# Graph attention on edges: 24 key tiles inside the edge loop instead of 16, one-hots on ScalarE, two banks of turned weights

**Profiler page.** One profiled execution on the slowest core, in us unless ns is written; L12 is line 12 of the kernel. 1 busy time (PEld: TensorE's weight loads), 2 busy tenths in 40 slices (PEclk: granted clock), 3 DMA queues, 4 the chain that ended last, 5 costly groups with the idle time before them and its releaser, 6 DMA issues. The chain is left out here.

```text
span 2798.0 us, 37387 instructions
## 1 busy us (share of the span) xinstructions
PE 2384.3 (85%) x11976; PEld 1861.3 (67%) x11976; DVE 1750.5 (63%) x3247; ACT 994.8 (36%) x1922; POOL 1186.6 (42%) x1145
## 2 busy tenths in 40 slices
PE   0888559999998998899989996999999838888887
PEld 0676436666666666666668885787777726666665
DVE  5565348787878778777833233678887724545453
ACT  1433111222222222121223332544444327666665
POOL 1333277777777777777400000002222224444434
PEclk9999879999999999999999998999999959999999
DMA  7677478888888888888544533234444447777776
GB/s 262 213 253 247 157 235 262 257 266 256 258 252 258 248 253 257 259 251 253 171 146 162 161 130 125 76 118 171 158 171 157 159 147 163 151 165 152 154 146 104
DMA packets 243814, 544.64 MB, mean 195 GB/s; under 512 B 47087, under 2 KB 54383, under 8 KB 243636
## 3 DMA queue, kind: packets, MB, share of 16 engines
q0 software_dynamic: 103312, 316.04, 41.3%
q1 hardware_dynamic: 140324, 226.40, 24.1%
HBM read 351.22 MB, written 191.25 MB: 194 GB/s over the span
## 5 line engine op out<-in xcount | busy, mean ns | idle before, releaser
L779 POOL DMA_INDIRECT ea_rows<-vtab,ea_ix x784 | 759.2, 968 | 267.2 <-issue 226.3
L1078 PE MATMUL ea_pn<-ea_rows,ea_hot 128*97 128x264 f32 x1568 | 497.8, 400 | 80.3 <-DVE ea_rows L853 74.6
L1079 PE MATMUL ea_px<-ea_rows,ea_hot 128*97 128x264 f32 x1568 | 489.5, 395 | 0.0
L853 DVE TENSOR_TENSOR ea_rows<-ea_rows,ea_pb 128x2048 f32<-128x2048 f32 x196 | 445.9, 2275 | 1.7
L1078 PEld LDWEIGHTS ea_pn<-ea_rows,ea_hot 128*97 128x97 f32 x1568 | 253.3, 168 | 180.7 <-DVE ea_rows L853 97.1
L2243 POOL DMA_INDIRECT out_dram<-ex_y,ex_to x128 | 210.9, 1648 | 304.0 <-DVE ex_y L2344 275.2
L1079 PEld LDWEIGHTS ea_px<-ea_rows,ea_hot 128*97 128x97 f32 x1568 | 264.1, 168 | 97.6 <-issue 8.8
L975 ACT ACTIVATE ea_sums<-ea_pn 97x264 f32<-97x264 f32 x196 | 76.1, 388 | 664.0 <-PE ea_px L1079 664.0
L1776 POOL DMA_INDIRECT xe<-qr_x,qr_at x98 | 98.7, 1007 | 445.5 <-DVE qr_at L2016 418.0
L514 PE MATMUL pn_pV<-c_wval,pn_xT 128*128 128x264 f32 x784 | 199.7, 412 | 33.5 <-ACT pn_xT L357 33.5
L2377 PE MATMUL ex_ph<-ex_xTs,ex_w1s 128*128 128x512 f32 x768 | 194.5, 403 | 15.7 <-DVE ex_y L2344 14.2
(11 more groups left out here) (347 smaller groups left out, 4011.4 us busy)
## 6 DMA issues: line engine op xcount, KB each, us to landing
acc<-ea_sums SPq DMA_DIRECT2D x196, 198.0 KB
xe<-ks_blank POOLq DMA_DIRECT2D x8, 4144.0 KB
ex_x<-xe SPq DMA_DIRECT2D x32, 1036.0 KB
acc<-pn_blank SPq DMA_DIRECT2D x7, 1848.0 KB
qr_ac<-acc SPq DMA_DIRECT2D x49, 264.0 KB
vtab<-pn_v SPq DMA_DIRECT2D x49, 260.0 KB, 3.5
pn_x<-in_x SPq DMA_DIRECT2D x49, 256.0 KB, 6.9
xnT<-pn_xT SPq DMA_DIRECT2D x49, 256.0 KB, 2.1
```

What stands on the lines that cost most here:

```text
L779: pool.indirect_dma_start(out=rows[:, q, t, 0:VW], out_offset=None, in_=dram["vtab"], in_offset=bass.IndirectOffsetOnAxis(ap=ix[:, q, t:t ...
L853: nc.vector.tensor_tensor(part, part, bc(weight.unsqueeze(3), [P, GT, H, HF]), ALU.mult).then_inc(scaled, 1)
L1078: nc.tensor.matmul(pn[g % 2][0:WR + 1, 0:VH], hot[:, g % 2, s, :], rows[:, q, t, 0:VH], start=(s == 0), stop=(s == GT - 1))
L1079: last = nc.tensor.matmul(px[g % 2][0:WR + 1, 0:VH], hot[:, g % 2, s, :], rows[:, q, t, VH:AW], start=(s == 0), stop=(s == GT - 1))
```

**Old kernel.**

| what | value |
|---|---|
| median of 3 runs | 2798.48 us |
| profiled execution | 2799.75 us, span 2798.0 us |
| TensorE (PE) busy | 2384.3 us, 85% |
| VectorE (DVE) busy | 1750.5 us, 63% |
| ScalarE (ACT) busy | 994.8 us, 36% |
| GpSimd (POOL) busy | 1186.6 us, 42% |
| row gathers of the edge loop (L779) | 784, 759.2 us busy, 267.2 us idle before them |

**Task.**

```python
xn = _layernorm(x)
# graph attention (8 heads of 64)
e = el[src] + er[dst]; e = jnp.where(e >= 0, e, 0.2 * e)
e_max = segment_max(e, dst); exp_e = exp(e - e_max[dst])
a = exp_e / maximum(segment_sum(exp_e, dst)[dst], 1e-16)
rst = segment_sum(feat_v[src] * a[:, :, None], dst)
# linear attention: sums over all nodes of the key side
K_phi = feature_map(xn @ Wk, omega_k); V = xn @ Wv
KV = einsum('bhsm,bhsd->bhmd', K_phi, V); K_ones = K_phi.sum(axis=2)
```

**Patch.**

- `NKEY` 24 instead of 16; a key tile takes eight groups (`KS = 2 * BG`), starting at group 1; its steps stand closer together.
- The one-hots are made by ScalarE, as relu(1 - (rank - place)^2), two groups ahead, from places in SBUF instead of PSUM.
- The turned weights alternate between two PSUM banks; `returned` runs after group 2 instead of ahead of group 3.
- Indices are loaded six batches ahead on semaphores of their own; the stops of the scans stay three ahead.
- `key_sums` has 25 tiles; a merge takes 12 tiles with some steps paired; a blanking transfer goes out every third tile instead of every fourth.

```diff
-NKEY = 16
+RI = 2 * RS
+NKEY = 24
...
-        pb = psum(ctx, nc, "ea_pb")
+        pb = [psum(ctx, nc, f"ea_pb{i}") for i in range(2)]
...
-        KS = 3 * BG
+        KS = 2 * BG
...
-            i, p = divmod(n, KS)
-            return (i, p) if i < NKEY else (None, None)
+            i, p = divmod(n - 1, KS)
+            return (i, p + 1) if 0 <= i < NKEY else (None, None)
...
             def index(b):
-                q, u = b % RS, b // RS
-                if u:
-                    sp.wait_ge(gathered[q], u * GS)
+                if b >= RI:
+                    sp.wait_ge(gathered[(b - RI) % RS], ((b - RI) // RS + 1) * GS)
+                sp.dma_start(ix[:, b % RI, :], dram["src_em"][b]).then_inc(ix_loaded[b % RI], 16)
+
+            def stops(b):
+                q = b % RS
+                if b >= RS:
                     sp.wait_ge(scanned, b - RS + 1)
-                sp.dma_start(ix[:, q, :], dram["src_em"][b]).then_inc(ix_loaded[q], 16)
-                sp.dma_start(pen[:, q, :], ...).then_inc(ix_loaded[q], 16)
+                sp.dma_start(pen[:, q, :], ...).then_inc(pen_loaded[q], 16)
...
             def scale(b, g):
...
-                if n >= 2:
-                    dve.wait_ge(grouped, n - 1)
-                nc.vector.tensor_tensor(hot[:, g % 2, :, :], bc(colp[:, 0:WR + 1].unsqueeze(1), [P, GT, WR + 1]),
-                                        bc(C["rank"][:, n * GT:(n + 1) * GT].unsqueeze(2), [P, GT, WR + 1]),
-                                        ALU.is_equal).then_inc(hotted, 1)
...
             def keys(n):                # VectorE
-                if p == 5:
+                if p == 4:
                     key_norms(i)
-                if p == 8:
+                if p == 6:
                     key_argue(i)
-                if p == 9 and i + 1 < NKEY:
+                if p == 7 and i + 1 < NKEY:
                     key_split(i + 1)
...
+            def hit(n):                 # ScalarE
+                for s in range(GT):
+                    last = nc.scalar.activation(hot[:, n % 2, s, :], places[:, :], ACT.Square, scale=-1.0,
+                                                bias=C["rank"][:, n * GT + s:n * GT + s + 1])
+                last.then_inc(squared, 1)
+                act.wait_ge(squared, n + 1)
+                nc.scalar.activation(hot[:, n % 2, :, :], hot[:, n % 2, :, :], ACT.Relu, scale=-1.0, bias=1.0).then_inc(hotted, 1)
...
                     nc.scalar.activation(sums[0:WR + 1, g, VH:AW], px[g % 2][0:WR + 1, 0:VH], ACT.Copy).then_inc(evacuated, 1)
+                    if b * BG + g + 2 < NB * BG:
+                        hit(b * BG + g + 2)
...
                     pe.wait_ge(scaled, n + 1)
-                    if g == BG - 1 and more:
-                        returned(b + 1)
                     pe.wait_ge(hotted, n + 1)
...
+                    if g == 2 and more:
+                        returned(b + 1)
...
-        MERGE = 16
+        MERGE = 12
+        LINKS = ((0,), (1, 2), (3,), (4,), (5,), (6, 7), (8,), (9,), (10,), (11,), (12, 13), (14, 15))
...
-                if s % 4 == 1 and filled < EX:
+                if s % 3 == 1 and filled < EX:
```

More of the change, by code:

```diff
@@ L655, in edge_attention @@
         GS = BT * 16
-        ix = fixed(ctx, nc, "ea_ix", [P, RS, BT], I32)
+        ix = fixed(ctx, nc, "ea_ix", [P, RI, BT], I32)
         rows = fixed(ctx, nc, "ea_rows", [P, RS, BT, AW])
@@ L682, in edge_attention @@
         pz = psum(ctx, nc, "ea_pz")
-        pb = psum(ctx, nc, "ea_pb")
+        pb = [psum(ctx, nc, f"ea_pb{i}") for i in range(2)]
         pn = [psum(ctx, nc, f"ea_pn{i}") for i in range(2)]
         px = [psum(ctx, nc, f"ea_px{i}") for i in range(2)]
-        colp = psum(ctx, nc, "ea_colp")
         pk = psum(ctx, nc, "ea_pk")
-        ix_loaded = sems(ctx, nc, "ea", " ".join(f"ix{q}" for q in range(RS)))
+        places = fixed(ctx, nc, "ea_places", [P, WR + 1])
+        ix_loaded = sems(ctx, nc, "ea", " ".join(f"ix{q}" for q in range(RI)))
+        pen_loaded = sems(ctx, nc, "ea", " ".join(f"pen{q}" for q in range(RS)))
         gathered = sems(ctx, nc, "ea", " ".join(f"ga{q}" for q in range(RS)))
@@ L693, in edge_attention @@
         (added, scored, turned, ran, topped, scanned, weighted, back, extras, scaled, hotted, grouped,
-         evacuated, cols_copied) = sems(ctx, nc, "ea", "added scored turned ran topped scanned weighted back extras scaled hotted "
-                                                       "grouped evacuated colscopied")
+         evacuated, cols_copied, squared) = sems(ctx, nc, "ea", "added scored turned ran topped scanned weighted back extras scaled hotted "
+                                                       "grouped evacuated colscopied squared")
         first_loaded, numbered, placed, fetched, led, er_turned, going, er_spread, er_back, er_kept = sems(
@@ L720, in index @@
             def index(b):
-                q, u = b % RS, b // RS
-                if u:
-                    sp.wait_ge(gathered[q], u * GS)
+                if b >= RI:
[4 more added lines that the diff above has]
+                if b >= RS:
                     sp.wait_ge(scanned, b - RS + 1)
-                sp.dma_start(ix[:, q, :], dram["src_em"][b]).then_inc(ix_loaded[q], 16)
-                sp.dma_start(pen[:, q, :], bc(dram["pen"][b * BG:(b + 1) * BG, :].unsqueeze(1), [BG, H, GE + 1])).then_inc(ix_loaded[q], 16)
+                sp.dma_start(pen[:, q, :], bc(dram["pen"][b * BG:(b + 1) * BG, :].unsqueeze(1), [BG, H, GE + 1])).then_inc(pen_loaded[q], 16)
             def leads(k):
@@ L749, in key_row @@
                 sp.dma_start(kx[:, :, :], dram["xnT"][i]).then_inc(kx_loaded, 16)
+            for b in range(RI):
+                index(b)
             for b in range(RS):
-                index(b)
+                stops(b)
             key_row(0)
@@ L756, in _ @@
             for b in range(NB):
+                if b + RI < NB:
+                    index(b + RI)
                 if b + RS < NB:
-                    index(b + RS)
+                    stops(b + RS)
                 if b % 2 == 0 and b // 2 + 2 < NS:
                     leads(b // 2 + 2)
-                if b % 3 == 0 and b // 3 + 1 < NKEY:
-                    key_row(b // 3 + 1)
+                if b % 2 == 0 and b // 2 + 1 < NKEY:
+                    key_row(b // 2 + 1)
                 for g in range(BG):
@@ L771, in gather @@
                 q, u = b % RS, b // RS
-                pool.wait_ge(ix_loaded[q], u * 32 + 32)
+                pool.wait_ge(ix_loaded[b % RI], b // RI * 16 + 16)
                 for t in range(BT):
@@ L779, in gather @@
                     pool.indirect_dma_start(out=rows[:, q, t, 0:VW], out_offset=None, in_=dram["vtab"],
-                                            in_offset=bass.IndirectOffsetOnAxis(ap=ix[:, q, t:t + 1], axis=0)).then_inc(gathered[q], 16)
+                                            in_offset=bass.IndirectOffsetOnAxis(ap=ix[:, b % RI, t:t + 1], axis=0)).then_inc(gathered[q], 16)
             def lead_rows():
@@ L830, in scan @@
                 dve.wait_ge(turned, b + 1)
-                dve.wait_ge(ix_loaded[q], u * 32 + 32)
+                dve.wait_ge(pen_loaded[q], u * 16 + 16)
                 nc.vector.tensor_tensor_scan(run[:, :], pen[:, q, 0:GE], pz[0:GC, :], LOW, ALU.add, ALU.max).then_inc(ran, 1)
@@ L842, in extend @@
                 nc.vector.tensor_copy(rows[:, q, :, D:D + H].rearrange("p (g s) h -> p s g h", s=GT),
-                                      pb[:, 0:BT * H].rearrange("p (s g h) -> p s g h", s=GT, g=BG))
+                                      pb[b % 2][:, 0:BT * H].rearrange("p (s g h) -> p s g h", s=GT, g=BG))
                 nc.vector.tensor_tensor(rows[:, q, :, D + H:AW].rearrange("p (g s) h -> p s g h", s=GT),
-                                        pb[:, BT * H:2 * BT * H].rearrange("p (s g h) -> p s g h", s=GT, g=BG),
+                                        pb[b % 2][:, BT * H:2 * BT * H].rearrange("p (s g h) -> p s g h", s=GT, g=BG),
                                         bc(C["first"][:, b * BT:(b + 1) * BT].rearrange("p (g s) -> p s g", s=GT).unsqueeze(3),
@@ L849, in scale @@
             def scale(b, g):
-                q, n = b % RS, b * BG + g
+                q = b % RS
                 part = rows[:, q, g * GT:(g + 1) * GT, 0:D].rearrange("p s (h f) -> p s h f", f=HF)
-                weight = pb[:, 0:BT * H].rearrange("p (s g h) -> p s g h", s=GT, g=BG)[:, :, g, :]
+                weight = pb[b % 2][:, 0:BT * H].rearrange("p (s g h) -> p s g h", s=GT, g=BG)[:, :, g, :]
                 nc.vector.tensor_tensor(part, part, bc(weight.unsqueeze(3), [P, GT, H, HF]),
                                         ALU.mult).then_inc(scaled, 1)
-                if n >= 2:
-                    dve.wait_ge(grouped, n - 1)
-                nc.vector.tensor_tensor(hot[:, g % 2, :, :], bc(colp[:, 0:WR + 1].unsqueeze(1), [P, GT, WR + 1]),
```

(63 more changed lines are left out.)

**Forecast.** GpSimd's gathers (20.1 us a batch) were the floor, with TensorE rising level to 20.0. From 2798 us, minus 65 for the key stage, plus 4 for merging and 15 for the loop, gave 2752 us, range 2722 to 2790.

**Outcome.** New time over old: 0.9956, so close to no change.

The changed kernel takes 2783.05 us against 2794.97 us (seven runs each): ratio 0.9956, 95% interval [0.994, 0.9973], 12 us less. The profiled execution has a span of 2781.3 us, 16.7 us less than before. The forecast of 46 us was right in direction and four times too large.

The account below looks back on a forecast made before the run.

Parts of the forecast that it names:

- The later stage, the row of key tiles behind the loop, loses 65 us: Key stage behind the edge loop: eight key tiles of 8.1 us TensorE time each move into the loop, saving 65 us.
- the paired merge steps cost 4 of them: Key stage: merge steps that now share a tile give back perhaps 4 us of the saving.
- both waits shrink: Edge loop, per 850 us: GpSimd's 25.8 us for stop and index loads and TensorE's 65 us for scaled rows get shorter.
- The loop grows by 15 us: Edge loop of 49 batches: a batch takes 20.8 us against 20.5, or 15 us over the loop.
- 0.8 us a batch: Edge loop: TensorE's remaining wait, for the running maximum between groups one and two and the drain of each key tile.
- ScalarE has room for the one-hots: Edge loop: ScalarE, busy 41 us of 200, can take over the one-hots from VectorE.
- the way to a slower kernel, at 88 us: Edge loop: VectorE and ScalarE answers on TensorE's path add 1.8 us a batch, giving 2825 us; slower had chance 0.06.
- A batch takes 20.5 us: Edge loop before the change: 9.75 batches in 200 us of steady state, TensorE busy 18.7 us of each.
- the floor of the gathers is 20.1: Edge loop: GpSimd sets the floor with sixteen gathers of 1.256 us a batch, 20.1 us, or 985 us for all 784.
- The 288 ns of the forecast: Edge loop, GpSimd: issue time of about 288 ns following each 968 ns gather.

**Why the prediction was wrong in size.**

**Main cause.** The change put 2 us of ScalarE work (one-hot and key copy) ahead of the copy that hands the spread scores of the next two batches to VectorE (from here on: the er copy). VectorE waited 5.9 us for it in every second batch, against 1.8 before, and the scaling that TensorE needed next stood behind that wait in VectorE's order. With that copy alone moved ahead of ScalarE's work for group 3, the last of a batch's four, the changed kernel took 2721.3 us instead of 2783.1: 62 us. With it just behind the copying of group 3's sums out of PSUM, where the kernel before has it, and ahead of the new work, it took 2734.5 us, so about 49 of the 62 us belong to the new work and 13 to the old place.

The Trainium skill, PSUM — Partial Sum Buffer, section "Engine vs sequencer instructions", says that the queues of ScalarE, VectorE and GpSimd are strict FIFO. The trace agrees: the scaling of group 1, which doesn't read the scores, began at 1029.57 us, 1.5 us after the score addition that had waited 5.87 us ahead of it.

Point by point:

- "The later stage, the row of key tiles behind the loop, loses 65 us, and the paired merge steps cost 4 of them." Right: the stage shrank from 287.4 to 224.2 us, 63 us.
- "The one-hot leaves VectorE, the turn comes earlier, both waits shrink." Half right: in 850 us of the loop GpSimd's wait for loads (25.8 us) disappeared and VectorE's for turned weights went from 103.8 to 48.7 us; TensorE's for scaled rows did not shrink (65.1 and 68.2 us). Of the time that VectorE won it spent much waiting for ScalarE's er copy (36.7 us before, 117.8 after).
- "The loop grows by 15 us." This term failed: it grew by 41, which is 26 of the 29 us by which the profiled executions (16.7 us apart) miss the forecast of 46; 5 us more lie in stages behind the key stage and were not followed. The step behind the term was that only the running maximum between groups and the emptying of each key tile would hold TensorE up, 0.8 us a batch. TensorE stayed idle 1.85 us a batch, before and after, while its work rose from 19.3 to 20.2 us. With the er copy moved ahead of group 3 it was busy 20.0 and idle 0.7, close to the forecast, and with that move in both kernels the loop grew by 13.8 us, near the 15 of the sum. So the wait for the er copy is what the term left out.
- "ScalarE has room for the one-hots, 41 us busy of 200." True as a share (101 of 200 after) and beside the point: what counted was what stood in its queue ahead of one short copy. The forecast did name ScalarE's answers on TensorE's path as the way to a slower kernel, at 88 us, but gave slower 6% and put none of it into the sum.
- "A batch takes 20.5 us, the floor of the gathers is 20.1." Both were low. Over 800 us, not 200, a batch took 21.1 us before. In the changed kernel with the er copy early GpSimd waited for nothing but its own issue: 618 gathers in 800 us, 1.294 us each or 20.7 us a batch, 991 ns for a gather (968 before) and 305 ns of issue. In the kernel before with the er copy early it was 626 gathers of 976 ns, 20.4 us a batch with 6 us of waits; why a gather's own time differs stays open. The 288 ns of the forecast divided the issue time by all gathers, also those whose idle time the profile puts down to another releaser.
- The move of the tiles didn't pay by itself: alone it took 2793.3 us against 2796.5, not clear of noise, with the loop 50 us longer. The loop's changes alone took 2789.5 us; the wait for the er copy came with them (5.1 us each). With the er copy early in both, the kernel before took 2774.9 us and the changed one 2721.3, some 54 us apart: a gain of the forecast size was there, behind this one wait. How it divides between the tiles and the loop's changes was not measured with the copy early.

**What to carry to other kernels.**

When work moves to an engine with room, list what it will stand in front of in that engine's order, and who waits for those; a busy share doesn't tell. Put short copies that release another engine ahead of bulk work that is needed two steps later. Take a loop's period from several hundred microseconds and count by something that every turn does equally often.

**What was not expected of the hardware.**

- A one-hot that VectorE wrote in one instruction of 550 ns takes ScalarE five, 1.16 us for four squares (their records last 371 ns each in the mean, so they overlap) and 0.53 us for the last step.
- Behind a hole of 2.97 us in TensorE's work, which ended at 801.46 us in the kernel before, the granted clock fell. The stretch that ends with the hole, and the next two (the clock is the third number from the end):

```profile
795.00:801.40 6.40, 3.49 (x16) 2.29 (x14) 6.26 (x9) 1.78 (x4) 3.71 (x4) 1.00 0.68 229
801.40:805.90 4.50, 4.44 (x13) 3.00 (x14) 2.62 (x2) 0.00 (x0) 3.28 (x5) 0.62 0.80 229
805.90:815.00 9.10, 9.10 (x51) 7.03 (x50) 6.48 (x9) 1.86 (x5) 6.97 (x8) 1.00 0.79 228
```

  It fell to a mean of 0.62 (most of the stretch at the lower of the two levels, 1.2 GHz) and came back to 1.00. In the changed loop, where TensorE's longest wait for scaled rows was 1.7 us, it was 1.00 over 800 us, against 0.98 before.
